# Message stage of a four-layer graph kernel: the last group's totals between the second and the third denominator product

### What is the reference?

```python
dif = h[src] - h[dst]
hidden = relu(dif @ W1 + b1)
att = sigmoid(relu(hidden @ W2 + b2)[:, 0])
denom = segment_sum(att, src, num_segments=n_nodes)
w = att / denom[src]
msg = w[:, None] * h[src]
out = segment_sum(msg, dst, num_segments=n_nodes)
x = layernorm(x + out)
```

### What was edited?

In each step TensorE does the last group's totals after the first two denominator products of the current group, and the third and the fourth product after the totals. Before, all four products came first. No operation is added or taken away.

```diff
@@ edges_4 (TensorE) @@
                 tr, prev = st.tile(0), st.tile(-1)
                 if tr:
                     tr.now(pe, q4["src_hot"])
-                    for j in range(J):
-                        den_rows(tr, j)
+                    den_rows(tr, 0)
+                    den_rows(tr, 1)
                 if prev:
                     prev.now(pe, q4["dst_eq"])
                     prev.now(pe, q4["msg"])
                     ...
                     last.then_inc(q4["sum"][prev.s], 1)
+                if tr:
+                    den_rows(tr, 2)
+                    den_rows(tr, 3)
```

### What did one profiled run look like?

One profiled execution on the slowest core, in us unless ns is written; L12 is line 12 of the kernel. 1 busy time (PEld: TensorE's weight loads), 2 busy tenths in 40 slices (PEclk: granted clock), 3 DMA queues, 4 the chain that ended last, 5 costly groups with the idle time before them and its releaser, 6 DMA issues. The chain is left out here.

```text
span 5508.2 us, 95992 instructions
## 1 busy us (share of the span) xinstructions
PE 4186.0 (76%) x22679; PEld 3320.9 (60%) x22679; DVE 4349.8 (79%) x12258; ACT 3152.2 (57%) x6779; POOL 3938.0 (71%) x7341
## 2 busy tenths in 40 slices
PE   3489996554444469999999999999996888888300
PEld 3478785544444457777777777777773444777200
DVE  7967776877777769999999999999994555666677
ACT  0078775332333358888888888888881111555466
POOL 5736777777777667777777777777777776566544
PEclk6599998666666689999999999999998999999655
DMA  7898975877777732222222222222223333566687
GB/s 252 319 335 252 256 175 111 237 227 214 224 217 221 207 104 87 92 86 93 86 93 91 88 91 88 92 87 93 89 72 96 100 103 94 106 114 114 184 306 287
DMA packets 420621, 851.22 MB, mean 155 GB/s; under 512 B 107740, under 2 KB 211692, under 8 KB 376524
## 3 DMA queue, kind: packets, MB, share of 16 engines
q1 hardware_dynamic: 263596, 644.64, 34.0%
q0 software_dynamic: 137984, 99.75, 12.8%
q10 hardware_dynamic: 18848, 104.72, 4.9%
HBM read 478.21 MB, written 370.69 MB: 154 GB/s over the span
## 5 line engine op out<-in xcount | busy, mean ns | idle before, releaser
L745 POOL DMA_INDIRECT agg<-fd,uniq x392 | 653.7, 1668 | 300.8 <-issue 231.0
L1592 ACT ACTIVATE x2s<-vb,nbias,nry 128x128 f32<-128x128 f32 x784 | 323.9, 484 | 285.8 <-POOL fd L859 260.5
L1688 PE MATMUL bk<-ident,fc 128*128 128x128 f32 x392 | 87.4, 363 | 500.5 <-DVE fc L1153 457.5
L745 POOL DMA_INDIRECT x<-fd,uniq x196 | 311.2, 1588 | 183.2 <-ACT fd L1654 133.0
L745 POOL DMA_INDIRECT attr<-ag,uniq x196 | 325.9, 1663 | 130.2 <-issue 85.8
L1677 PEld LDWEIGHTS bk<-w4s,prod 128*128 128x128 f32 x3136 | 365.0, 192 | 71.3 <-issue 37.9
L1677 PE MATMUL bk<-w4s,prod 128*128 128x128 f32 x3136 | 397.3, 280 | 5.3 <-DVE t L1216 2.8
L1677 PE MATMUL bk<-fc,big 128*128 128x128 f32 x3136 | 392.3, 280 | 5.3 <-DVE fc L1090 4.1
L1677 PEld LDWEIGHTS bk<-fc,big 128*128 128x128 f32 x3136 | 374.7, 196 | 15.5 <-DVE fc L1090 13.9
L1688 PEld LDWEIGHTS bk<-ident,fc 128*128 128x128 f32 x392 | 57.3, 183 | 512.3 <-DVE fc L1153 436.9
L859 POOL TENSOR_TENSOR fd<-x2s,b4b 128x512 f32<-128x512 f32 x196 | 344.6, 1758 | 23.5 <-issue 23.3
(11 more groups left out here) (306 smaller groups left out, 14637.1 us busy)
## 6 DMA issues: line engine op xcount, KB each, us to landing
agg<-row ACTq DMA_DIRECT2D x49, 1024.0 KB
rr_low<-ends SPq DMA_DIRECT2D x196, 256.0 KB, 3.7
agg<-row SPq DMA_DIRECT2D x49, 1024.0 KB, 6.5
fa<-x SPq DMA_DIRECT2D x196, 256.0 KB, 2.6
fc<-agg SPq DMA_DIRECT2D x196, 256.0 KB, 2.9
x<-fe SPq DMA_DIRECT2D x196, 256.0 KB, 2.2
out_dram<-big SPq DMA_DIRECT2D x49, 1024.0 KB, 4.8
attr<-zeros SPq DMA_DIRECT2D x49, 776.0 KB, 7.7
```

The source lines that it names most:

```text
L745: nc.gpsimd.indirect_dma_start(tab, bass.IndirectOffsetOnAxis(unique(tr.t, j, v), 0), tiles[j], None, compute_op=ALU.add).then_inc(done, 16)
L1592: last = nc.scalar.activation(x2s[:, tr.s, j, :], vb[:, tr.s, j, :], ACT.Identity, bias=nbias[:, before.s, 0, j:j + 1], scale=nry[:, befor ...
L1688: last = nc.tensor.transpose(bank[0:w, j * P:(j + 1) * P], tile[:, s, j, 0:w], ident[:])
```

### How long did it take before?

| | before |
|---|---|
| time, median of 3 runs | 5557.77 us (5505.98 to 5584.3) |
| profiled execution: its time, its span | 5509.99 us, 5508.2 us |
| granted clock, mean | 0.862 |
| TensorE busy in the span | 4186.0 us (76%) |
| VectorE busy in the span | 4349.8 us (79%) |
| TensorE busy from 4840 to 4890 us | 42.03 of 50 us |
| VectorE busy from 4840 to 4890 us | 33.92 of 50 us |

### What happened to the run time?

Change in run time: +3.2%.

The kernel after the change takes 5725.39 us (median; 5706.48 to 5741.19), beside 5547.11 us for the kernel before (5505.98 to 5584.3), both as medians of four runs. The ratio is 1.0322, 95% interval 1.024 to 1.0404: slower, by some 178 us. The prediction had 5655 us with a range up to 5725 us.

A forecast was written before the change was run, and what follows sets the result against it. The prediction took a serial VectorE-TensorE loop to bound the message stage: 11.1 us per group, 1.9 us more, 92 us over 48 groups, plus some 5 us for the clock, on the time before, giving 5655 us, range 5600 to 5725 us.

The forecast's parts named there:

- The stage becomes one loop over the mask: Message stage: TensorE's next first product waits for VectorE's source mask, behind the late picks, weights and messages; 1.9 us more per group.
- The sum of the loop, 11.1 us per group: Message stage, mask to mask: 6.16, about 1.0, 3.35, 0.48 and 0.1 us in series, against a 9.17 us period before.
- its cost of 92 us: Message stage: 1.9 us more per group over 48 groups.
- the two products and the totals: TensorE's first part of the loop in the message stage, put at 6.16 us.
- the mask with its hand-over: VectorE's source mask, 0.48 us, and the hand-over closing the loop, 0.1 us.
- the two groups taken: Two message-stage groups of the kernel before, from which the prediction took its period of 9.17 us.
- The wait before the third product goes: TensorE's wait for VectorE's first pick, 1.09 us in the group shown, vanishes as picks run beside the totals.
- The clock, "a small loss at 73% is likely, some 5 us": TensorE in the message stage, busy about 8 of 11 us: a slightly lower granted clock, some 5 us in all.
- a lasting fall: TensorE's granted clock staying low in the message stage, over 200 us; named as giving the range's upper side.

### Why was the prediction wrong?

The direction and the loop were right, the size was not: 108 us were forecast (5655 less the 5547 of before) or 97 against the median then at hand, and 178 us came. The main cause of the outcome is the new order's wait of 3.4 us per group, in which TensorE has nothing to do until VectorE has made the next source mask, and it costs twice. Of the 197.6 us that the stage grew by in the traces, about 78 us come from the groups being one serial loop, and about 119 us from a clock at half rate behind each wait.

- **The stage becomes one loop over the mask: right.** The trace after shows the first product released by the mask behind 3.43 us of idle time. With only the mask moved ahead of the third pick, and the new order kept, the kernel took 5493.31 us beside 5501.58 us for the kernel before (ratio 0.9979, 0.9937 to 1.0022), while the same early mask in the old order changed nothing (0.9987, 0.9959 to 1.0015).
- **The sum of the loop, 11.1 us per group: right, its cost of 92 us somewhat high.** With the clock held at 1.00 by 14 unused products in the wait, a group took 11.04 us, and the kernel took 73.6 us more than the kernel before (78.4 us in the traces). Two terms were off and nearly cancel: the two products and the totals took 5.93 us where 6.16 us were put down, and the mask with its hand-over took 0.77 us where 0.58 us were. The cost came out below 92 us because 48 groups of the one kernel took 10.91 us each as a mean, and of the kernel before 9.27 us and not the 9.17 us of the two groups taken.
- **The wait before the third product goes: right.** After the change the third product starts without a wait. VectorE's third pick now waits 5.5 us for the totals and that product, but this is not what lengthens the group: with the early mask it still waited 1.58 us, and the loss was gone.
- **The clock, "a small loss at 73% is likely, some 5 us": wrong.** This is the step that failed. The clock was judged from busy shares of wide windows, 84% with a clock of 1.00 and 54% with 0.66, and 73% was taken as nearly good enough. In fact the wait is one block of 3.4 us in nearly every group. Within one group the granted clock was 1.00 before the wait and 0.50 over the 5.3 us behind it, and the two products and the totals took 8.58 us, where they took 5.93 us with the wait filled: 2.65 us in a group. Over 48 groups the term measured 642.7 - 523.5 = 119.2 us, not 5. The prediction named a lasting fall, with over 200 us, as a risk only, and had no term for a fall that comes back in each group. Nor did its range hold that risk: the upper side, 5725 us, lies 70 us above the forecast.

The clock's fall is told by the Trainium skill too, in "TensorE: Matmul & The Clock Gate", Part 1: the array's clock is throttled by default and activity releases it, at full or at half rate. This trace agrees, with 1.00 and 0.50 in stretches of one group. The same page of the Trainium skill, under "HAM oscillation — how this bites in real kernels", has a kernel that waits in each turn of its loop, there for a DMA, and starts each turn slow. This trace agrees on the slow start, for 2.65 us in a group; the wait here is for VectorE.

What stays open: why the clock fell behind some waits of 1.9 us and not behind others of the same length, and likewise behind single waits of the kernel before. No run here separates that.

### What carries over to other kernels?

Ahead of moving work on one engine, ask for both engines what is left to cover the chain between them: the totals hid VectorE's last picks, the messages and the mask, and no busy share shows that. If a new wait stands in every turn of a loop, price the products behind it at the slow clock as well; here that was more than the wait itself. And before an order is given up, look whether the one operation that closes the loop can be made earlier: moving a 0.5 us mask took back the whole loss. It gained nothing beyond that, as the new order with the early mask took 5493.31 us and the old order with it 5495.64 us.

### What did the runs show of the hardware?

- The busy share of a wide window does not tell the granted clock. TensorE was busy for 42.03 of 50 us at a clock of 1.00 in the kernel before, and for 42.49 of 50 us (4800 to 4850 us) at 0.93 with 7 unused products in each group and waits of 1.9 us.
- A wait of 3.4 us in each group brought the clock to 0.50 each time in the steady part of the stage. With waits of 1.9 us it fell behind some and not behind others, and in the kernel before it fell behind a wait of 1.56 us and not behind the one of 1.09 us in the group ahead.
- It can fall after work has begun again: behind a wait of 1.88 us the first product's first record ran at full speed (0.49 us), and 1.2 us later a record took 0.63 us that took 0.40 us in the next group.
- A float32 product of 128 x 128 shows as two records. 28 of them took 6.42 us and 14 took 3.29 us, both at full clock.
- VectorE's source mask takes 0.48 us or 0.62 to 0.65 us with the same shape. In the changed kernel one that began together with an indirect DMA on GpSimd (4902.03) took 0.48 us, and one that began 0.68 us after GpSimd had started one (4914.93 and 4915.61) took 0.62 us. In the kernel before, one that began 0.92 us after such a start (4848.22) took 0.48 us. The cause was not tried.
